# Decoder layer on one core: weighted values split by segment, batches paired, and a subtraction moved from GpSimd to VectorE

### What is the reference?

```python
scores = jnp.einsum('bhsk,bhtk->bhst', qq, kk) / scale      # per segment of 64 tokens
scores = jnp.where(causal_mask, scores, -jnp.inf)
att_dot = jax.nn.softmax(scores, axis=-1) @ vv
att_mem = sigma_q @ mem / (sigma_q @ z)                     # mem, z: from the segments before
sigma_k = jax.nn.elu(kk) + 1.0
...
att = beta * att_mem + (1.0 - beta) * att_dot
out = att.reshape(Bsz, SEG, H * DV) @ Wo
```

### What was edited?

- The four batches of a half are held as two pairs, j = b // 2. In odd batches the halves of the partitions are swapped: `queries_at` puts the first segment's queries of an odd batch on partitions 64 to 127 and the second's on 0 to 63. So one row of 128 partitions holds the first segment's softmax weights of both batches of a pair, another the second's, another the linear weights.
- `weights` has three groups of 64 columns for a pair (linear, second segment, first segment) in place of two for a batch, with no zeros in it, and DVE writes it with two instructions in place of three.
- The transposes are still four: for each pair one of 128 columns and one of 64 columns.
- The product with the values is split by the values' segment: `far` (second segment, value rows 64 to 127, 64 columns, into bank 7) and `near` (first segment, value rows 0 to 63, 128 columns, into bank 5), eight products in place of four.
- The linear scores of odd batches come out on partitions 0 to 63 in place of 64 to 127.
- `add_memory` is one DVE instruction in place of two, and the copy of line 558 is half as wide.
- The low halves of the looped weights (`split_qk`, `split_wv`) are made by DVE, after `add_memory` and before its wait for the transposes. POOL keeps the first two of each and the output weights.
- Three fills at the start are left out.

```diff
-    weights = sb("a_weights", [P, HB, 2, SEG], F32)
+    weights = sb("a_weights", [P, HP, 3, SEG], F32)
...
-    weights_t = sb("a_weights_t", [P, HB, 3, SEG], F32)
+    weights_t = sb("a_weights_t", [P, HP, 4, SEG], F32)
...
+    near_ps = c.bank[5][:, :].rearrange("p (b g s) -> p b g s", b=HB, g=2)
+    far_ps = c.bank[7][:, 0:HB * SEG].rearrange("p (b s) -> p b s", b=HB)
...
+    def queries_at(b, seg):
+
+        low = (b + seg) % 2 == 0
+        return slice(0, SEG) if low else slice(SEG, 2 * SEG)
+
+    def late_place(b):
+        return 1 - b % 2
...
@@ GpSimd, in each step @@
-                if s.follows(2):
-                    split_qk(s.n + 2, s.member)
-                if s.member == 1 and s.follows(3):
-                    split_wv(s.pair + 2, s.slot)
...
@@ ScalarE @@
-                act.wait_ge(att_done, n + 1)
-                for i in range(2):
-                    out = att[:, 2 * i:2 * i + 2, :, bass.ds(h, 1), :].rearrange("p b g h s -> p (h b) g s")
-                    act.activation(out, att_ps[i][:, :, 0:2, :], ACT.Copy, scale=gate[:, 1, bass.ds(h, 1)]).then_inc(att_ready, 1)
+                act.wait_ge(near_done, n + 1)
+                act.activation(att_of(h, 0), near_ps[:, :, 1, :], ACT.Copy, scale=gate[:, 1, bass.ds(h, 1)]).then_inc(att_ready, 1)
+                act.wait_ge(far_done, n + 1)
+                act.activation(att_of(h, 1), far_ps, ACT.Copy, scale=gate[:, 1, bass.ds(h, 1)]).then_inc(att_ready, 1)
...
@@ VectorE @@
-                for seg in range(2):
-                    rows = slice(seg * SEG, (seg + 1) * SEG)
-                    dve.tensor_tensor(weights[rows, :, seg, :], probs[rows, :, :],
-                                      inv[rows, 0, :].unsqueeze(2).to_broadcast([SEG, HB, SEG]), ALU.mult)
-                dve.tensor_tensor(weights[SEG:P, :, 0, :], lin_ps[SEG:P, :, 0:SEG],
-                                  inv[SEG:P, 1, :].unsqueeze(2).to_broadcast([SEG, HB, SEG]), ALU.mult).then_inc(weights_ready, 1)
+                dve.tensor_tensor(weights[:, :, 1:3, :], probs[:, :, :, :],
+                                  inv[:, 0:HB].rearrange("p (j g) -> p j g", j=HP).unsqueeze(3).to_broadcast([P, HP, 2, SEG]),
+                                  ALU.mult)
+                dve.tensor_tensor(weights[:, :, 0, :], lin_ps[:, :, 0:SEG],
+                                  inv[:, HB:HB + HP].unsqueeze(2).to_broadcast([P, HP, SEG]), ALU.mult).then_inc(weights_ready, 1)
...
+                if s.follows(2):
+                    split_qk(s.n + 2, s.member)
+                if s.member == 1 and s.follows(3):
+                    split_wv(s.pair + 2, s.slot)
...
-                dve.tensor_copy(weights_t[SEG:P, :, 0:2, :].rearrange("p b g s -> p b (g s)"), t_ps[SEG:P, :, :]).then_inc(wt_ready, 1)
+                dve.tensor_copy(weights_t[SEG:P, :, 0:2, :], t_ps[SEG:P, :, 0:2, :]).then_inc(wt_ready, 1)
...
@@ TensorE @@
-                    last = pe.matmul(lin_ps[SEG:P, b, :], sigma[:, 0, b, 0:SEG], sigma[:, 1, b, :], start=True, stop=True)
+                    last = pe.matmul(lin_ps[queries_at(b, 1), b // 2, :], sigma[:, 0, b, 0:SEG], sigma[:, 1, b, :], start=True, stop=True)
...
-                for b in range(HB):
-                    last = pe.transpose(t_ps[:, b, :], weights[:, b, :, :].rearrange("p g t -> p (g t)"), c.ident[:, :])
+                for j in range(HP):
+                    flat = weights[:, j, :, :].rearrange("p g t -> p (g t)")
+                    pe.transpose(t_ps[:, j, 0:2, :].rearrange("p g s -> p (g s)"), flat[:, 0:2 * SEG], c.ident[:, :])
+                    last = pe.transpose(t_ps[0:SEG, j, 2:4, :].rearrange("p g s -> p (g s)"), flat[:, 2 * SEG:3 * SEG], c.ident[:, :])
...
-                    last = pe.matmul(att_ps[b // 2][:, b % 2, :, :], v_sb[:, s.slot, b, cols], weights_t[:, b, :, :],
+                    far = pe.matmul(far_ps[:, b, :], v_sb[SEG:P, s.slot, b, cols], weights_t[SEG:P, b // 2, late_place(b), :],
+                                    start=True, stop=True)
+                    step_between = 1 if b % 2 == 0 else 3
+                    both = slice(late_place(b), late_place(b) + step_between + 1, step_between)
+                    near = pe.matmul(near_ps[:, b, :, :], v_sb[0:SEG, s.slot, b, cols], weights_t[0:SEG, b // 2, both, :],
                                      start=True, stop=True)
```

More of the change, by code:

```diff
@@ L22 @@
 HB = 4
+HP = HB // 2
 HALVES = B // HB
@@ L171, in attention_phase @@
     q_ps, k_ps = c.bank[0], c.bank[1]
[L172 to L176, removed]
+    soft_ps = c.bank[2][:, 0:HB * SEG].rearrange("p (j g t) -> p j g t", j=HP, g=2)
+    lin_ps = c.bank[3][:, 0:HP * (SEG + 1)].rearrange("p (j t) -> p j t", j=HP)
+    t_ps = c.bank[4][:, :].rearrange("p (j g s) -> p j g s", j=HP, g=4)
+    near_ps = c.bank[5][:, :].rearrange("p (b g s) -> p b g s", b=HB, g=2)
+    far_ps = c.bank[7][:, 0:HB * SEG].rearrange("p (b s) -> p b s", b=HB)
     v_ps = c.bank[6].rearrange("p (b n) -> p b n", b=2)
@@ L353, in near_weights @@
                 act.wait_ge(t_done, n + 1)
-                act.activation(weights_t[0:SEG, :, 0:3:2, :], t_ps[0:SEG, :, :].rearrange("p b (g s) -> p b g s", g=2),
-                               ACT.Copy).then_inc(wt_near_ready, 1)
+                act.activation(weights_t[0:SEG, :, :, :], t_ps[0:SEG, :, :, :], ACT.Copy).then_inc(wt_near_ready, 1)
             def cross_copy(part):
@@ L435, in step @@
                 act.wait_ge(shifted_ready, s.n + 1)
-                act.activation(probs[:, :, :], shifted[:, :, :], ACT.Exp, scale=ATT_SCALE).then_inc(probs_ready, 1)
+                act.activation(probs[:, :, :, :], shifted[:, :, :, :], ACT.Exp, scale=ATT_SCALE).then_inc(probs_ready, 1)
                 if s.looped or s.h > 0:
@@ L458, in step @@
                     if not s.at(0, 0):
-                        act.wait_ge(att_done, s.n)
+                        act.wait_ge(near_done, s.n)
+                        act.wait_ge(far_done, s.n)
                     evacuate_values(s.n + 2, s.member, 1 - s.slot)
@@ L557, in step, with split_qk, split_wv @@
                 dve.wait_ge(t_done, s.n + 1)
-                dve.tensor_copy(weights_t[SEG:P, :, 0:2, :].rearrange("p b g s -> p b (g s)"), t_ps[SEG:P, :, :]).then_inc(wt_ready, 1)
+                dve.tensor_copy(weights_t[SEG:P, :, 0:2, :], t_ps[SEG:P, :, 0:2, :]).then_inc(wt_ready, 1)
                 if not s.at(HALVES - 1, H - 1):
                     sigma_of(s.n + 1)
-            def add_memory(h, n):
[L564 to L569, removed]
+            def split_qk(n, slot):
+                dve.wait_ge(qk_hi_ready, n + 1)
+                dve.tensor_tensor(qk_lo[:, slot, :], qk_raw[:, slot, :], qk_hi[:, slot, :], ALU.subtract).then_inc(qk_lo_ready, 1)
+            def split_wv(group, slot):
+                dve.wait_ge(wv_hi_ready, group + 1)
+                dve.tensor_tensor(wv_lo[:, slot, :, :], wv_raw[:, slot, :, :], wv_hi[:, slot, :, :],
+                                  ALU.subtract).then_inc(wv_lo_ready, 1)
+            def add_memory(h, n):
+                dve.wait_ge(att_ready, n * 2 + 2)
+                out = att_of(h, 1)
+                dve.scalar_tensor_tensor(out=out, in0=near_ps[:, :, 0, :], scalar=gate[:, 0, bass.ds(h, 1)],
+                                         in1=out, op0=ALU.mult, op1=ALU.add).then_inc(memory_added, 1)
             def split_att(b):
@@ L664, in soft_scores @@
                 for b in range(HB):
-                    for seg in range(2):
+                    for seg in (b % 2, 1 - b % 2):
                         at = slice(seg * SEG, (seg + 1) * SEG)
-                        last = pe.matmul(soft_ps[at, b, :], q_sb[:, b, at], k_sb[:, b, at], start=False, stop=True,
-                                         skip_group_check=True)
+                        last = pe.matmul(soft_ps[queries_at(b, seg), b // 2, 1 - seg, :], q_sb[:, b, at], k_sb[:, b, at],
+                                         start=False, stop=True, skip_group_check=True)
                 last.then_inc(soft_done, 1)
```

39 lines of the change are left out of this document (21 added, 18 removed).

### What does the profiler show before the change?

The page is one execution under the profiler, slowest core; times in us unless marked ns, Lnnn a source line. Parts: engine busy times, 40 slices in busy tenths (PEclk is TensorE's granted clock), DMA queues, the critical chain, the costliest instruction groups (busy, mean ns, idle before and its releaser), DMA issues. The chain is left out here.

```text
span 593.5 us, 11050 instructions
## 1 busy us (share of the span) xinstructions
PE 525.9 (89%) x3807; PEld 416.9 (70%) x3816; DVE 360.2 (61%) x726; ACT 303.8 (51%) x739; POOL 164.3 (28%) x169
## 2 busy tenths in 40 slices
PE   2789999999899999999989899998529999999970
PEld 2678888888798888888769777776414666666650
DVE  6478878877855878788748366666551332333334
ACT  4556766677625667666673178888202222222220
POOL 5322222225401221223100207533011333333320
PEclk9989999999999999999999899999758999999995
DMA  9411111111000111110000394220200111111117
GB/s 269 134 51 55 54 52 47 41 53 54 23 33 19 40 51 53 53 53 18 1 2 1 124 421 166 72 72 2 72 18 25 47 53 44 44 53 44 44 36 212
DMA packets 20688, 40.17 MB, mean 68 GB/s; under 512 B 2592, under 2 KB 10800, under 8 KB 19632
## 3 DMA queue, kind: packets, MB, share of 16 engines
q1 hardware_dynamic: 17808, 33.31, 16.9%
q0 software_dynamic: 2240, 6.04, 3.3%
q10 hardware_dynamic: 608, 0.39, 0.3%
HBM read 34.62 MB, written 5.11 MB: 67 GB/s over the span
## 5 line engine op out<-in xcount | busy, mean ns | idle before, releaser
L300 POOL TENSOR_TENSOR a_qk_lo<-a_qk_raw,a_qk_hi 128x512 fp32r<-128x512 f32 x32 | 45.5, 1421 | 201.0 <-ACT a_qk_hi L344 201.0
L1535 PE MATMUL psum<-expert_w,e_x_cols 128*128 x184 | 89.2, 610 | 1.1 <-ACT e_x_cols L1367 1.1
L546 DVE TENSOR_TENSOR a_weights<-a_probs,a_inv 64x256 f32<-64x256 f32 x64 | 65.7, 1027 | 2.1
L1380 ACT ACTIVATE e_inner_hi<-psum 128x512 fp32r<-128x512 f32 x23 | 13.7, 597 | 91.4 <-PE psum L1543 91.4
L632 PE MATMUL psum<-a_xt_hi,a_qk_hi 128*128 128x512 f32 x128 | 54.3, 424 | 2.0 <-DVE a_xt_lo L504 2.0
L759 PE MATMUL psum<-a_weights_t,a_v 128*128 128x192 f32 x256 | 51.4, 345 | 3.4 <-issue 0.9
L1535 PEld LDWEIGHTS psum<-expert_w,e_x_cols 128*128 128x128 f32 x184 | 32.6, 196 | 25.9 <-issue 25.9
L632 PE MATMUL psum<-a_xt_hi,a_qk_lo 128*128 128x512 f32 x128 | 50.6, 396 | 0.0
L632 PE MATMUL psum<-a_xt_lo,a_qk_hi 128*128 128x512 f32 x128 | 50.5, 394 | 0.0
L937 ACT ACTIVATE x_probs<-psum,x_neg_max 128x128 f32<-128x128 f32 x128 | 45.4, 376 | 8.0 <-DVE x_neg_max L995 8.0
L759 PEld LDWEIGHTS psum<-a_weights_t,a_v 128*128 128x128 f32 x256 | 41.9, 194 | 7.9 <-DVE a_weights_t L558 4.9
(11 more groups left out here) (221 smaller groups left out, 1285.5 us busy)
## 6 DMA issues: line engine op xcount, KB each, us to landing
a_qk_raw<-in_wqk SPq DMA_DIRECT2D x32, 256.0 KB, 2.7
expert_w<-in_expert_w SPq DMA_DIRECT2D x8, 1024.0 KB, 12.5
a_wv_raw<-in_wv SPq DMA_DIRECT2D x17, 256.0 KB, 2.8
x_xn_t<-in_expert_wo SPq DMA_DIRECT2D x8, 512.0 KB, 3.5
x_sb<-in_x SPq DMA_DIRECT2D x2, 512.0 KB, 4.6
x_k_t<-in_wo SPq DMA_DIRECT2D x1, 1024.0 KB, 10.3
x_v<-in_wo SPq DMA_DIRECT2D x1, 1024.0 KB, 12.8
xn_dram<-xn SPq DMA_DIRECT2D x1, 1024.0 KB, 4.4
```

Source lines behind the costliest of these rows:

```text
L300: pool.tensor_tensor(qk_lo[:, slot, :], qk_raw[:, slot, :], qk_hi[:, slot, :], ALU.subtract).then_inc(qk_lo_ready, 1)
L546: dve.tensor_tensor(weights[rows, :, seg, :], probs[rows, :, :], inv[rows, 0, :].unsqueeze(2).to_broadcast([SEG, HB, SEG]), ALU.mult)
L1535: last = pe.matmul(h_ps[slot][i], x_cols[:, slot, k, :], c.expert_w[:, bass.ds(at + (i * KD + k) * M, M)], start=k == 0, stop=k == KD - 1)
```

### What were the times without the change?

| | us |
|---|---|
| median of 3 runs | 596.59 (594.94 to 596.8) |
| profiled execution, its time | 595.28 |
| profiled execution, its span | 593.5 |
| PE busy | 525.9 (89%) |
| DVE busy | 360.2 (61%) |
| ACT busy | 303.8 (51%) |
| POOL busy | 164.3 (28%) |

### What happened to the run time?

Change in run time: -4.1%.

The changed kernel takes 572.3 us (median of four runs, 570.46 to 574.12) where the kernel before, measured beside it, takes 596.7: a ratio of 0.959, 95% interval 0.956 to 0.962. It is faster, as forecast, but by twice as much: 24 us instead of 12. The profiled execution took 570.46 us; its span is 568.7 us against 593.5.

A forecast was written before the change was run, and what follows sets the result against it. PE's own chain was taken to bound each head step. Steps -6.5, late steps -2.4, first head -3.0 and ends of the halves +0.3 sum to -11.6 us, giving 584.0 us, range 570 to 594.

The forecast's parts named there:

- rival 2: Transposes on PE: the narrow ones change no division of the array, -0.45 us for a step, 570.0 us; chance 0.13.
- The transposes: PE, head step: alternating 128 and 64 columns adds four changes of the array's division at 0.15, +0.60 us.
- rival 1: Transposes on PE: the narrow ones run as ordinary f32 products of two MATMULs, +0.22 us for a step, 590.8; chance 0.12.
- The products with the values: PE, head step: products on two halves of the rows run side by side, 1.50 to 1.08 us, -0.42.
- Rival 3: Products with the values: the row halves do not run side by side, 598.9 us, or 611.3 in the dearer form; chance 0.14.
- The linear scores: PE, head step: alternating between halves of the array's columns turns eight at 0.06 into four, -0.24 us.
- The wait for the copies: PE before the products with the values: smaller DVE copy and a change of division cover the wait, -0.15 us a step.
- The late steps: Six steps where PE waits for weights held up by POOL: moving looped subtractions to DVE removes them, -2.4 us.
- The first head: PE's wait for the weights shortens (1.7) and the products behind keep full clock (1.3), -3.0 us.
- the two ways named: First head: DVE's subtraction precedes POOL's instruction, ACT's copy ending at 30.7; or waits for POOL, copy ending at 31.5 us.
- The ends of the halves: The memory's instruction comes after both gate products and is longer by some 0.13 us, twice: +0.3 us.
- rival 4: DVE's copy waits for the subtractions, late by 0.5 us in 16 steps, 8 us: 592.0; chance 0.07.

The follow-up runs named there:

- narrow products: The changed kernel with each step's two 64-column transposes made ordinary f32 products with the identity, alternating with the wide transposes; 590.15 us, ratio 0.991.
- one half: The changed kernel with odd batches' linear scores sent, from the second head on, to the even ones' half of the array's columns; 578.98 us, 0.971.

### Why was the prediction right, and where it failed?

The direction and the mechanism of the gain were right. The size failed at one term. The measured 572.3 lies in the range of 570 to 594 only because rival 2 set its lower end; the forecast's own 579 to 588 missed it, and by the prediction's own sign, transposes that "still take 0.44", it was wrong there.

**The transposes, the step that failed.** "+0.60 for four" changes of the array's division, 18.6 us over 31 steps; measured 0.00. The price itself was nearly right: 0.12 to 0.13 us on average where I took 0.15 from the earlier trace rows. But here it is paid by products. I took "a transpose beside a narrower product" as the same kind of neighbour as a transpose beside a narrower transpose; in the earlier trace rows it was the product on 32 columns that divided the array. This is rival 2, with its chance of 0.13: its step of -0.66 is the measured one, in part by luck, since two things that it leaves out, -0.06 in the wait and +0.04 in the projections, nearly cancel. The Trainium skill, "TensorEngine Tiling (Array Packing)", Restrictions, says that tiling by columns disables the transpose mode for f32. I read it as a reason for rival 1 (no transpose mode, two MATMULs); read the other way round, a transpose in f32 would never be divided by columns. The trace agrees with the second reading: one MATMUL each, 0.11 apart.

**The products with the values**: -0.42 foreseen, -0.41 measured. Rival 3 is out: the halves run together although one streams 64 and the other 128 columns. The Trainium skill, "TensorE: Matmul & The Clock Gate", section LDWEIGHTS, has a load's time set by its columns; the far products alone at 0.11 agree, and the pairs at 0.11 show that two loads on different rows also run together.

**The linear scores**: -0.24 foreseen, -0.23 measured, and 0.23 given back on one half.

**The wait for the copies**: -0.15 foreseen, -0.06 measured. The 0.15 rested on a change of division covering the copies. With narrow products that cover is there and the gap shrinks to 0.62 us; with transposes it isn't, and the products start 0.10 us behind ACT's copy in the usual step; in a few, as that of 7.41 us, the copy itself is later.

**A step in sum**: -0.21 foreseen, -0.66 measured (the projections gave back up to 0.04).

**The late steps**: -2.4 foreseen, -2.5 measured, but either part of the change would have won it alone; I credited it to the move. That only instructions with two operands in SBUF are held up, I read from an instruction that began at 103.59, when POOL had ended at 103.39; the changed kernel's first head shows it (0.43 for the copy, 0.91 for sigma). **The first head**: -3.0 foreseen, -3.3 measured, the products at 31.56 us at full clock. It went the first of the two ways named, DVE's subtraction ahead of POOL and ACT's copy last, but to the second way's time: the first mask product came 1.2 us later than before, and ACT's copy ended at 31.46, not at 30.7. That 31.56 nearly meets a time named is luck. **The ends of the halves**: +0.3 foreseen, +1.9 measured, with 1.3 of half clock and 0.3 of ACT's late copy that I did not foresee there. **DVE's slack** held (1.68 us with two subtractions, about 1 foreseen); rival 4's place became real only without pairing.

Open: why the projections of a step take 4.31 to 4.33 us in the changed kernel and 4.29 in some others, and what decides whether a stretch between or behind the heads runs at half clock.

### What carries over to other kernels?

A price belongs to the instruction that showed it: before a switching cost is taken over, ask which of the two neighbours pays it, and give the case in which the other kind doesn't pay more than a small chance. Halves of the rows and halves of the columns can be paired for what one product costs, in any order that keeps partners within four MATMULs of each other, as far as these f32 products show. When an edit sits in a loop, read its price from the loop's period, since the clock moves whole times by more than many edits do.

### What did the runs show of the hardware?

- An f32 transpose of 64 columns between two of 128 costs 0.11 us, like any of them; an f32 product of 64 columns there costs 0.22 plus, on average, 0.12 to 0.13 for each change of division.
- A MATMUL whose half of the array is free starts ahead of three that stand before it: four far ones alone, then both halves at 0.11 for a pair. In groups of four MATMULs at most 0.02 us of a step is lost.
- An f32 MATMUL with 128 columns of weights takes 0.11 us alone whether it streams 64 or 128 columns.
- The stretch behind the last head ran 24 us at a granted clock of 0.52 in one kernel and at 1.00 in another with the same code there.
